# Attention steps reordered: a projection behind each operand split, and two of the four score products moved up

## The diff under test

The plain step's order Q Q K K T T V C T T V C, then scores 0 and 1, becomes Q Q K T T, score 0, K C, score 1, T T V C V. In a late step the second V goes behind the transposes of the layer norm. The first two transposes of "last" go into the step before it, and its outputs go behind the layer norm's transposes. The prologue does its layer norm ahead of the values, and in the second half its statistics are taken in the MLP before. The second MLP's first two tiles come behind the outputs of the second block's attention, and not ahead of them. ScalarE, VectorE and GpSimd take their parts in matching order; in the plain step ScalarE's exponentials 0 and 1 stand ahead of the two context splits. The diff, cut to the orders, VectorE's plain step and TensorE's program:

```diff
-STEP = Q[:2] + K[:2] + T[:2] + [V[0], C[0]] + T[2:] + [V[1], C[1]] + O
+AHEAD = each("T", 1, 2)
+BODY = K[:1] + T[:2] + [K[1], C[0]] + T[2:] + [V[0], C[1]]
+STEP = Q[:2] + BODY + [V[1]] + O
+STEP_AHEAD = Q[:2] + BODY + [V[1]] + O[:3] + AHEAD + O[3:]
...
 def late_step(p):
-    return (K[:2] + T[:2] + [V[0], C[0]] + T[2:] + [V[1], C[1]] + each("L", p) + O[:2] + Q[:2] + O[2:])
-
-
-LAST = T[:2] + [C[0]] + T[2:] + [C[1]] + O[:2] + each("L", 0) + O[2:]
-PRO = each("Y", 0) + K[:2] + [V[0]] + each("Y", 1) + [V[1]] + each("L", 0) + Q[:2]
-PRO_NEXT = K[:2] + V[:2] + each("L", 0) + Q[:2]
+    return BODY + each("L", p) + [V[1]] + O[:2] + Q[:2] + O[2:]
+
+
+LAST = [C[0]] + T[2:] + [C[1]] + each("L", 0) + O
+PRO = each("Y", 0) + K[:2] + each("L", 0) + [V[0]] + each("Y", 1) + Q[:2] + [V[1]]
+PRO_NEXT = each("L", 0) + K[:2] + [V[0]] + Q[:2] + [V[1]]
...
 MLP_IN = F0 + each("L", 1) + G0[:3] + F1 + G0[3:] + G1J
-MLP_IN2 = MLP_IN[2:]
 MLP_MID = F0 + F1 + G0 + G1J
 MLP_L1 = F0 + F1 + G0 + G1J[:2] + each("X", 0) + G1J[2:] + each("X", 1)
-MLP_CTX = F0 + each("Y", 0) + F1 + G0 + each("Y", 1) + G1J
+Y0, Y1 = each("Y", 0), each("Y", 1)
+MLP_CTX = ([e for pair in zip(F0, Y0) for e in pair] + [F1[0]] + G0 +
+           [F1[1], Y1[0], F1[2], Y1[1], F1[3], Y1[2], Y1[3]] + G1J)
...
-    return plan + [("c", u, G1 - 1)] + each("L", 0) + [("x", u, 1)] + F0[:2] + [("o", u, 0), ("o", u, 1)]
+    return plan + [("c", u, G1 - 1)] + each("L", 0) + [("x", u, 1), ("o", u, 0), ("o", u, 1)]
...
+            put(HP - 1 - a, Seg("step", STEP, h, n, phase=a, p=1, scores=B_STEP),
                 Seg("step", STEP, h, n + 1, phase=a, p=0, scores=B_STEP))
             if a == 0:
                 put(1, Seg("step", late_step(0), h, n + HP - 1, phase=1, p=1, late=True, scores=B_STEP))
             else:
-                put(1, Seg("last", LAST, h, n + HP - 1, phase=2, p=1))
+                put(1, Seg("step", STEP, h, n + HP - 2, phase=a, p=1, scores=B_STEP))
+                put(1, Seg("step", STEP_AHEAD, h, n + HP - 1, phase=a, p=0, scores=B_STEP))
+                ahead = segs[-1][1][0]
+                put(1, Seg("last", LAST, h, n + HP - 1, phase=2, p=1, src=ahead))
...
             def pro(s):
                 if s.h == 0:
                     pe.wait_ge(ctx_ld[0], 16)
                     for k in range(KD):
                         from_xn(s, ("Y", 0, k))
+                else:
+                    ln_transposes(s, 0, ln_of(s, 0))
                 pe.wait_ge(w_lo[WK], s.n + 1)
                 if s.h == 0:
                     pe.wait_ge(ring_free, s.job(("Y", 0, 3)) + 5)
                 else:
                     pe.wait_ge(ring_free, s.begin() + 4)
-                k_jobs(s, None, 0)
+                k_job(s, None, 0, 0)
+                k_job(s, None, 0, 1)
+                if s.h == 0:
+                    ln_transposes(s, 0, ln_of(s, 0))
                 pe.wait_ge(w_lo[WV], s.n + 1)
-                proj_v(s, None, V[0], [(cT, 0), (cT, 1)])
+                v_job(s, None, 0, 0)
                 if s.h == 0:
                     pe.wait_ge(ctx_ld[1], 16)
                     for k in range(KD):
                         from_res(s, ("Y", 1, k))
-                proj_v(s, None, V[1], [(cT, 2), (cT, 3)])
-                ln_transposes(s, 0, ln_of(s, 0))
                 pe.wait_ge(tmp_done, s.stage(("L", 0, 3)) + 3)
                 pe.wait_ge(w_lo[WQ], s.n + 1)
                 q_jobs(s, None, 0)
+                pe.wait_ge(ring_free, s.job(Q[0]) + 5)
+                scores(s.score(0), 0)
+                scores(s.score(1), 1)
+                v_job(s, None, 0, 1)
                 pe.wait_ge(ring_free, s.job(Q[1]) + 5)
-                for j in range(B_STEP):
-                    scores(s.score(j), j)
+                scores(s.score(2), 2)
+                scores(s.score(3), 3)
 
             def step(s, i):
                 p, n = s.p, s.set(i)
@@ -1351,25 +1435,31 @@
                     q_jobs(s, i, q)
                 if p == 1:
                     pe.wait_ge(w_lo[WK], n + 2)
-                if s.late and s.phase == 0:
-                    pe.wait_ge(ring_free, s.begin() + 4)
-                k_jobs(s, i, q)
+                if s.late and s.phase == 0 and s.h == 0:
+                    pe.wait_ge(ring_free, s.begin() + 3)
+                k_job(s, i, q, 0)
                 p_transposes(s, i, 0)
                 p_transposes(s, i, 1)
-                if p == 1:
-                    pe.wait_ge(w_lo[WV], n + 2)
-                proj_v(s, i, V[0], [(cT, q * TP), (cT, q * TP + 1)])
+                b = [s.score(j, i) for j in range(B_STEP)]
+                if not s.late:
+                    pe.wait_ge(ring_free, s.job(K[0], i) + 5)
+                    scores(b[0], 0)
+                k_job(s, i, q, 1)
                 pe.wait_ge(ring_free, s.job(T[1], i) + 5)
                 pe.wait_ge(tmp_done, s.stage0(i) + 2)
                 context(s, i, 0, p)
+                if not s.late:
+                    scores(b[1], 1)
                 p_transposes(s, i, 2)
                 p_transposes(s, i, 3)
-                proj_v(s, i, V[1], [(cT, q * TP + 2), (cT, q * TP + 3)])
+                if p == 1:
+                    pe.wait_ge(w_lo[WV], n + 2)
+                v_job(s, i, q, 0)
                 pe.wait_ge(ring_free, s.job(T[3], i) + 5)
                 context(s, i, 1, p)
-                b = [s.score(j, i) for j in range(B_STEP)]
                 if s.late:
                     ln_transposes(s, q, ln_of(s, q))
+                    v_job(s, i, q, 1)
                     if p == 0:
                         pe.wait_ge(w_lo[WO], n + 1)
                     pe.wait_ge(ring_free, s.job(C[1], i) + 5)
@@ -1379,42 +1469,43 @@
                     if p == 1:
                         pe.wait_ge(w_lo[WQ], n + 2)
                     q_jobs(s, i, q)
-                    pe.wait_ge(ring_free, s.job(Q[1], i) + 5)
+                    pe.wait_ge(ring_free, s.job(Q[0], i) + 5)
                     scores(b[0], 0)
                     scores(b[1], 1)
-                else:
-                    pe.wait_ge(ring_free, s.job(K[1], i) + 5)
-                    scores(b[0], 0)
-                    scores(b[1], 1)
-                    if p == 0:
-                        pe.wait_ge(w_lo[WO], n + 1)
-                    pe.wait_ge(ring_free, s.job(C[1], i) + 5)
-                    output(s, i, 0)
-                    output(s, i, 1)
+                    output(s, i, 2)
+                    pe.wait_ge(ring_free, s.job(Q[1], i) + 5)
                     scores(b[2], 2)
+                    output(s, i, 3)
+                    scores(b[3], 3)
+                    return
+
+                v_job(s, i, q, 1)
+                pe.wait_ge(ring_free, s.job(K[1], i) + 5)
+                if p == 0:
+                    pe.wait_ge(w_lo[WO], n + 1)
+                pe.wait_ge(ring_free, s.job(C[1], i) + 5)
+                output(s, i, 0)
+                output(s, i, 1)
+                scores(b[2], 2)
                 output(s, i, 2)
-                if s.late:
-                    scores(b[2], 2)
-                else:
-                    scores(b[3], 3)
+                scores(b[3], 3)
+                if s.ahead():
+                    p_transposes_ahead(s, 0)
+                    p_transposes_ahead(s, 1)
                 output(s, i, 3)
-                if s.late:
-                    scores(b[3], 3)
 
             def last(s):
-                for c in range(2):
-                    p_transposes(s, None, 2 * c)
-                    p_transposes(s, None, 2 * c + 1)
-                    pe.wait_ge(ring_free, s.job(T[2 * c + 1]) + 5)
-                    if c == 0:
-                        pe.wait_ge(tmp_done, s.stage0() + 2)
-                    context(s, None, c, 1)
+                pe.wait_ge(ring_free, s.src.job(AHEAD[1]) + 5)
+                pe.wait_ge(tmp_done, s.stage0() + 2)
+                context(s, None, 0, 1)
+                p_transposes(s, None, 2)
+                p_transposes(s, None, 3)
+                pe.wait_ge(ring_free, s.job(T[3]) + 5)
+                context(s, None, 1, 1)
+                ln_transposes(s, 0, ln_of(s, 0))
                 pe.wait_ge(ring_free, s.job(C[1]) + 5)
-                output(s, None, 0)
-                output(s, None, 1)
-                ln_transposes(s, 0, ln_of(s, 0))
-                output(s, None, 2)
-                output(s, None, 3)
+                for t in range(TP):
+                    output(s, None, t)
```

VectorE's order in a step, its middle and the end of the plain one:

```diff
                 t_lo(s, i, 0)
                 t_lo(s, i, 1)
-                stage_v(s, i, V[0], n + p)
+                if s.late:
+                    tile_stats(q, 3).then_inc(st_done, 1)
+                    aggregate(q, ln)
+                k_lo(s, i, 1)
+                b = [s.score(j, i) for j in range(B_STEP)]
+                if not s.late:
+                    nmax(b[0], 0, 0, SEQ + 1, SCALE0)
                 c_lo(s, i, 0)
                 t_lo(s, i, 2)
                 t_lo(s, i, 3)
```

(148 more changed lines are left out.)

129 lines of the change are left out of this document (71 added, 58 removed).

## The computation

```python
res = x; h = layer_norm(x, ln1_scale, ln1_offset)
x = res + cross_attention(h, xf_1, ...)          # 16 heads of 128
res = x; h = layer_norm(x, ln2_scale, ln2_offset)
x = res + cross_attention(h, xf_2, ...)
h = layer_norm(x, ln_mlp_scale, ln_mlp_offset)
x = x + gelu(h @ w_fc1 + b_fc1) @ w_fc2 + b_fc2
# cross_attention
qh, kh, vh = q_in @ wq + bq, kv_in @ wk + bk, kv_in @ wv + bv     # per head
kh, vh = concat(kh, bias_k), concat(vh, bias_v)
ctx = softmax(qh @ kh.T / sqrt(128)) @ vh
return ctx @ wo + bo
# second block: latents = x, input = ctx
q = latents @ q_w + q_b;  kv = concat(input, latents) @ kv_w + kv_b
attn = softmax(where(mask, q @ k.T / 32, -inf)) @ v @ out_w + out_b + latents
out = gelu(rmsnorm(attn) @ mlp_w1 + mlp_b1) @ mlp_w2 + mlp_b2 + latents
```

## Baseline

| what | before |
|---|---|
| median of 3 runs | 3686.86 us (3685.98 to 3691.48) |
| profiled execution | 3688.14 us, span 3686.3 us |
| TensorE busy | 3449.7 us (94%) |
| VectorE busy | 1947.9 us (53%) |
| ScalarE busy | 1706.0 us (46%) |
| GpSimd busy | 1356.1 us (37%) |
| mean granted TensorE clock | 0.979 |
| granted clock, 0 to 92 us and 1843 to 1935 us | 0.85 and 0.87 |
| granted clock, 184 to 553 us (plain steps) | 1.00 |

### Profiler output for the unedited kernel

The page is one execution under the profiler, slowest core; times in us unless marked ns, Lnnn a source line. Parts: engine busy times, 40 slices in busy tenths (PEclk is TensorE's granted clock), DMA queues, the critical chain, the costliest instruction groups (busy, mean ns, idle before and its releaser), DMA issues. The chain is left out here.

```text
span 3686.3 us, 56168 instructions
## 1 busy us (share of the span) xinstructions
PE 3449.7 (94%) x19904; PEld 2960.0 (80%) x19904; DVE 1947.9 (53%) x3568; ACT 1706.0 (46%) x3681; POOL 1356.1 (37%) x1454
## 2 busy tenths in 40 slices
PE   6999998999989999989979999989999899999899
PEld 5788887888878878877868888878888688788777
DVE  4444455444453378884244444554444534888742
ACT  3444443444433377773324444434444333777632
POOL 3334344343433244343233333343333322543421
PEclk8999999999999999999989999999999999999999
DMA  2101010010101211112111111101111112111111
GB/s 100 50 26 51 26 51 29 26 51 26 51 26 56 78 27 38 24 34 81 60 63 49 31 46 31 46 29 43 35 40 37 32 55 73 31 38 24 41 58 37
DMA packets 65814, 161.46 MB, mean 44 GB/s; under 512 B 21456, under 2 KB 21456, under 8 KB 64656
## 3 DMA queue, kind: packets, MB, share of 16 engines
q1 hardware_dynamic: 59136, 135.77, 12.0%
q0 software_dynamic: 6544, 23.91, 2.5%
HBM read 138.68 MB, written 8.39 MB: 40 GB/s over the span
## 5 line engine op out<-in xcount | busy, mean ns | idle before, releaser
L1251 PE MATMUL ring<-w_hi,arena 128*128 128x512 f32 x2176 | 730.2, 399 | 28.3 <-DVE arena L886 17.7
L446 POOL TENSOR_TENSOR w_lo<-w_raw,w_hi 128x1024 fp32r<-128x1024 f32 (+1 forms) x224 | 501.6, 2248 | 647.9 <-ACT w_hi L648 647.9
L479 POOL TENSOR_SCALAR probs<-probs,rc 128x256 f32<-128x256 f32 (+1 forms) x768 | 417.8, 560 | 469.0 <-DVE rc L923 468.5
L670 ACT ACTIVATE probs<-scores,nms 128x257 f32<-128x257 f32 (+1 forms) x768 | 411.1, 543 | 313.6 <-DVE nms L919 310.4
L1251 PE MATMUL ring<-hT_hi,w_hi 128*128 128x512 f32 (+1 forms) x1280 | 483.2, 378 | 47.6 <-POOL hT_lo L463 47.2
L1251 PEld LDWEIGHTS ring<-w_hi,arena 128*128 128x128 f32 x2176 | 409.1, 188 | 132.7 <-DVE arena L886 29.9
L1251 PE MATMUL ring<-hT_lo,w_hi 128*128 128x512 f32 (+1 forms) x1280 | 479.8, 375 | 0.0
L1251 PE MATMUL ring<-hT_hi,w_lo 128*128 128x512 f32 (+1 forms) x1280 | 479.6, 375 | 0.0
L886 DVE SCALAR_TENSOR_TENSOR arena<-ring,pa,arena 128x512 fp32r<-128x512 f32 x256 | 191.4, 749 | 491.4 <-ACT arena L660 491.4
L913 DVE TENSOR_TENSOR res<-ring,res 128x512 f32<-128x512 f32 x416 | 286.0, 690 | 304.5 <-PE ring L1251 300.7
L1251 PE MATMUL ring<-w_lo,arena 128*128 128x512 f32 x1088 | 427.9, 393 | 0.0
(11 more groups left out here) (97 smaller groups left out, 6273.8 us busy)
## 6 DMA issues: line engine op xcount, KB each, us to landing
w_raw<-wsets SPq DMA_DIRECT2D x208, 512.0 KB, 3.6
vr_raw<-vrows SPq DMA_DIRECT2D x52, 256.0 KB, 3.8
arena<-arena POOLq DMA_DIRECT2D x32, 256.0 KB, 3.1
res<-x SPq DMA_DIRECT2D x16, 256.0 KB, 3.8
latents<-res POOLq DMA_DIRECT2D x4, 1024.0 KB, 4.8
arena<-arena POOLq DMA_DIRECT2D x32, 128.0 KB, 2.2
res<-latents POOLq DMA_DIRECT2D x4, 1024.0 KB, 6.0
out<-res SPq DMA_DIRECT2D x16, 256.0 KB, 2.0
```

Of the source, the lines that this page charges most:

```text
L446: ins = g.tensor_tensor(W[1][:, lo:lo + width], w_raw[:, lo:lo + width], f32(W[0][:, lo:lo + width]), ALU.subtract)
L479: ins = g.tensor_scalar(dst[:, q, :], dst[:, q, :], rc[:, j, q:q + 1], 1.0, ALU.mult, ALU.mult)
L670: ins = a_.activation(dst[:, q, :], S[sp][:, q, 0:width], ACT.Exp, bias=nms[:, j, q:q + 1], scale=scale, accum_out=rsum[:, j, q:q + 1])
L1251: ins = t_.matmul(dst, lhs[a], rhs[b], start=(k == 0), stop=(k == n - 1))
```

## Expected

The prediction took TensorE, busy 94% of the span, to bound the kernel, so the change could only affect waits and clock. It summed 3687 - 132 + 78 = 3633 us, between 3590 and 3672 us.

## Measured

Change in run time: -1.7%.

The changed kernel takes 3626.39 us (median of 4 runs, 3625.9 to 3628.94) against 3687.45 us before in the same comparison: a ratio of 0.9834 with a 95% interval of 0.9817 to 0.9851, 61 us less. The profiled execution took 3626.38 us, with a span of 3624.6 us and a mean granted clock of 0.988 (0.979 before).

The account below looks back on a forecast made before the run.

Parts of the forecast that it names:

- 132 us off: Whole kernel: removed waits and regained clock, 64 us from long waits, 28 from contexts, 20 from smaller waits, 20 from clock.
- 78 on: 56 plain steps: added waits of about 1.4 us a step, 78 us in all, at score 0, second context and first output.
- The main cause of the gain: Few transitions, where the change is worth most: value jobs, outputs or keys fill the long gaps and statistics start earlier; 64 saved.
- the 28 that lay in plain steps: Contexts' wait for low parts of transposes, 34 us in total, shrinks with a whole key projection ahead: 28 us saved.
- the 82 us in the three long waits: Layer norm's low parts 47 us, normalised tiles 22, scores right behind their queries 13; some 18 us left, 64 saved.
- The clock: Stretches at 0.85 to 0.87 of the clock follow waits of up to 11 us; with these gone 20 us come back.
- 64 + 20 = 84: Waits removed: 64 us from the three long ones, another 20 us from smaller waits of the late and last steps.
- The new wait of score 0: Each of 56 plain steps: key's split outlasts the two transposes, a new wait of 0.8 to 1.1 us.
- The exponentials ahead of the context split: Plain steps, ScalarE: some 0.4 us put before the second context and up to 0.6 before the first output.
- The old context wait of 33.9 us: Contexts waiting for low parts of transposes, 0.99 us in a plain step, lose most of it: 28 us saved.
- The route by which the time would have been slower than before: Plain steps' splits and exponentials collide, losing 2.5 us each, 140 us added: about 3695 us; slower by over 0.2% given 0.08.

## Looking back

### Why the prediction was right, and which of its terms were off

The time, 3626 us, lies near the predicted 3633 (3590 to 3672), and the two sides of the sum were there: a gain at the few transitions and a loss in the many plain steps. That it came within 7 us is in part luck. The prediction took 132 us off and put 78 on; the traces have about 168 us off (109 at the transitions, 59 of old waits in plain steps) and 106 on (97 of new waits in plain steps, 9.5 in the second block's attention).

- **The main cause of the gain was foreseen.** At the starts of the halves, in the late steps and at the end of the second attention, a chain of statistics, normalised tiles, transposes and low parts of the layer norm had nothing to run beside it on TensorE, and the change puts projections or outputs beside it. In the traces everything outside plain steps and the second block's attention is 109 us shorter; the prediction had about 104 (its 132 less the 28 that lay in plain steps). With the prologues and the MLP ahead of the second one put back the kernel took 36 us more than the changed one (3662.6 us); with the late steps' second value projection put back ahead of the transposes 26 us more (3652.5 us); with the end of the second attention put back 21 us more (3647.3 us). Taken by the ratios to the kernel before, which was timed beside each, these are 32, 23 and 18 us. Together they cover 73 to 83 of the 109 us; that the rest lies in the other changes to the late steps (a key projection behind the transposes, statistics tile by tile) is not shown, as these were not put back alone.
- **One of the moves saved nothing.** The wait for the layer norm's low parts fell from 47.2 to 3.0 us, but 12.2 us of that (6.12 and 6.12 in the two halves) were ahead of the second MLP's first tiles. With the outputs of the second block's attention in front, these outputs wait 6.93 and 6.65 us for GpSimd's low part of the contexts, and the stretch takes 40.7 us against 40.2 before. The prediction expected 18 us to be left of the 82 us in the three long waits (low parts, normalised tiles, scores behind their queries); left are 8.3 us under these names, the 13.6 us here and 3.7 us for the low part of the query weights in the first prologue.
- **The clock was foreseen, but is worth more than was put on it.** The prediction put 20 us on it. The two late steps between the attentions went from a granted clock of 0.92 to 1.00, the end of the second attention from 0.81 to 1.00 and the first prologue from 0.86 to 0.94. Over the six stretches at the transitions as many products keep TensorE busy for 31 us less (7.2 us of it in those two late steps), most of which is the clock, and its idle time is 76 us less, where 64 + 20 = 84 were expected for the waits.
- **The new wait of score 0 was foreseen; its price was not.** Predicted was a wait of 0.8 to 1.1 us, by the key's split less the two transposes; the trace shows 0.77 and 1.05 us in turn. The prediction put the new waits of a plain step at 1.4 us, 78 us in all. With score 0 moved behind the second key projection and nothing else changed the kernel took 3535 us, 91 us less (96 by the ratios), or 1.6 to 1.7 us a step. So the term of 78 us was 13 to 18 us too small.
- **The exponentials ahead of the context split were over-priced.** Up to 0.6 us was expected ahead of the first output, and the trace has no wait there in the plain steps; of the 0.4 us ahead of the second context 0.19 is seen.
- **The plain steps' saving was mis-sized too.** The old context wait of 33.9 us was to give 28 us back. By the starts of the query projections a pair of plain steps takes 61.58 us before, 62.93 after the change and 59.46 with score 0 behind the second key, where nothing waits. So the old waits were worth 2.12 us a pair, 59 us in all: besides the 0.99 us ahead of one context there were 0.26 us ahead of the first output in every step, which the prediction did not count, and both cost more than their rows. The new waits cost 3.47 us a pair, 97 us in all. The errors of the two terms point opposite ways: the net was predicted at 78 - 28 = 50 us and measured at 38.
- **One term is missing.** The second block's attention, whose order the change leaves alone, took 6.3 us more in the first half and 3.2 us more in the second. In two 20 us windows from just behind its start the granted clock was 0.74 and then 1.00 before, and 0.71 and then 0.80 after, so the lower clock lasts longer. Why is open; in the six other kernels that were timed that stretch took 2.0 to 6.4 us more than before, but for one half of one of them, where it took the time of before.

The coupling was not seen ahead: with plain steps back in the old order the kernel took 3602.6 us, 24 us less than changed (28 by the ratios) and not the 38 us that the plain steps lose, because late scores 0 and 1 make the next late step's transposes wait 2.9 us, and the two late steps take 80 and not 71 us. The changed order gains by its transitions and by early scores, and loses over 90 us by one product that stands 2.7 us too early. The route by which the time would have been slower than before, a plain step losing 2.5 us, did not come about.

### What to carry to other kernels

Where operands are split on other engines, count from the end of a projection to the end of its split (here 1.6 us from the start of ScalarE's 0.69 us over VectorE's 0.75 us to the reader, 381.88 to 383.49 us in the changed kernel), and let the first reader stand behind at least that much other work; two transposes of 0.8 us don't cover it, one more projection of 2.7 us does. Price a wait that recurs in every step by the length of the step with and without it, not by its idle row. And look for long waits at the few transitions as well: each costs its idle time and then slower products.

### What the runs showed of the hardware

- A short wait costs more than its row. In the changed kernel two transposes start at 381.68 us and score 0 at 383.49, 1.81 us later with a wait of 0.77 us in its row; where nothing waits, the product behind two transposes starts 0.79 us after them. The wait thus moved the start by 1.02 us, 0.25 more than its row. Over a pair of plain steps waits of 2.20 us in the rows (0.77 + 1.05 + 2 x 0.19) cost 3.47 us, and before the change 1.51 us (0.99 + 2 x 0.26) cost 2.12. For a single bf16 product at the full clock the Trainium skill ("TensorE: Matmul & The Clock Gate", Part 2, Single matmul latency) has (398 + N) / 2.4 ns for N columns; by an estimate from that formula 0.17 us of it don't depend on the columns. No run here separates that part, and the 0.25 us is what was measured.
- One product of a projection takes 0.39 us in a row of others and 0.50 behind a wait of 0.3 us at the full clock, 2.4 GHz. Behind waits of 3.74 and 4.55 us, in stretches whose mean clock is below 1.00, it took 0.80 and 0.79 us, as at the lower level of 1.2 GHz. Behind another wait of 3.75 us, with the late steps' value projection put back, the clock fell only after the work had begun again: the first product took 0.50 us, and from the fourth on they took 0.63 us and started 0.43 us apart, where 0.23 is the distance at the full clock.

```profile
559.83 0.50 PE L1324 MATMUL ring<-hT_hi,w_hi 128*128 128x512 f32 x1 [3.75 <-POOL hT_lo L473]
...
560.77 0.63 PE L1324 MATMUL ring<-hT_hi,w_hi 128*128 128x512 f32 x1
561.20 0.63 PE L1324 MATMUL ring<-hT_lo,w_hi 128*128 128x512 f32 x1
```

- The second block's attention starts with a stretch of granted clock near 0.7, before and after, with waits of at most 2.1 us in it. In the changed kernel the clock fell there with no wait in the 15 us ahead of it: products of 256 columns take 0.28 us at 1259.71 us and 0.41 us at 1261.02. Windows: length, then busy time of TensorE, its weight loads, VectorE, ScalarE and GpSimd, the granted clock, DMA share and GB/s.

```profile
1296.00:1316.00 20.00, 17.53 (x81) 13.29 (x80) 13.77 (x26) 14.12 (x32) 11.48 (x14) 0.74 0.09 20
1316.00:1336.00 20.00, 17.86 (x121) 14.62 (x120) 17.36 (x34) 16.55 (x39) 13.36 (x16) 1.00 0.17 47
```

```profile
1262.00:1282.00 20.00, 16.91 (x77) 13.56 (x75) 12.42 (x22) 12.32 (x27) 10.31 (x14) 0.71 0.09 20
1282.00:1302.00 20.00, 17.85 (x94) 14.27 (x94) 15.54 (x27) 14.69 (x34) 11.23 (x13) 0.80 0.17 47
```

The first two windows are of the kernel before and the other two of the changed one.
